# Eight-core transformer stack: attention scores by fp32 products on 32 rows per head in place of stacked bf16 parts

**Profiler page.** How to read it: one execution, slowest core, us unless ns; L and a number is a source line. 1 busy time by engine, 2 the same in 40 slices (tenths; PEclk the granted TensorE clock), 3 DMA queues, 4 the chain that set the end, 5 groups by cost and what they waited for, 6 DMA issues and landing times.

```text
span 383.6 us, 8505 instructions; the slowest of 8 cores (380.2 to 383.6 us)
## 1 busy us (share of the span) xinstructions
PE 344.1 (90%) x2770; PEld 238.8 (62%) x2770; DVE 172.4 (45%) x466; ACT 174.2 (45%) x396; POOL 35.1 (9%) x100
## 2 busy tenths in 40 slices
PE   1979989889999989999998889999999989988886
PEld 1757655667665467765686677877765567544465
DVE  1432573264448425772143323425266327777333
ACT  1475455264337623342565232226036534777342
POOL 0620100042110010000011000000010020001000
PEclk9989999999999999999899999789999999999999
DMA  6999960000000000000000000000000000000000
GB/s 158 331 304 205 355 214 2 0 3 0 0 2 3 3 0 2 2 3 0 2 1 2 1 2 0 2 0 3 1 2 2 2 0 3 3 2 2 3 0 15
DMA packets 4634, 15.63 MB, mean 41 GB/s; under 512 B 651, under 2 KB 2603, under 8 KB 3952
## 3 DMA queue, kind: packets, MB, share of 16 engines
q1 hardware_dynamic: 4592, 15.08, 13.5%
HBM read 14.95 MB, written 0.13 MB: 39 GB/s over the span
## 4 chain that ended last, share of the span: by engine, by line
PE 75%; DVE 9%; issue 7%; ACT 6%; DMA 1%; DVEq 0%; SPq 0%; ACTq 0%; POOL 0%; POOLq 0%
PE banks L383 10%; PE banks L470 8%; PE banks L654 4%; PE banks L764 4%; PE banks L564 3%; PE banks L778 3%; PE banks L799 2%; PE banks L395 2%; PE banks L388 2%; DVE maxima L945 2%; PE banks L647 2%; PE banks L1056 2%; PE banks L1109 2%; PE banks L1123 2%; PE banks L681 1%
## 5 line engine op out<-in xcount | busy, mean ns | idle before, releaser
L383 PE MATMUL banks<-constants 128*128 128x256 bf16 x541 | 74.9, 285 | 0.0
L383 PEld LDWEIGHTS banks<-constants 128*128 128x128 bf16 x541 | 55.1, 103 | 15.7 <-issue 3.3
L887 ACT ACTIVATE arena<-banks 128x512 f32<-128x512 f32 x80 | 44.8, 595 | 25.6 <-PE banks L681 21.9
L945 DVE TENSOR_REDUCE maxima<-banks 128x2 f32<-128x512 f32 x73 | 47.2, 688 | 16.4 <-PE banks L564 11.2
L564 PE MATMUL banks<-key_stacks,query_stacks 64*128 64x256 bf16 x192 | 34.5, 268 | 1.0 <-ACT query_stacks L533 0.7
L654 PE MATMUL banks<-query_stacks,key_stacks 64*128 64x256 bf16 x192 | 30.1, 266 | 4.2 <-DVE maxima L945 3.1
L654 PEld LDWEIGHTS banks<-query_stacks,key_stacks 64*128 64x128 bf16 x192 | 14.3, 94 | 17.4 <-issue 17.2
L764 PE MATMUL banks<-arena,values_and_ones 128*32 128x256 f32 (+1 forms) x304 | 22.6, 381 | 0.0
L391 ACT ACTIVATE squared_tokens<-banks 128x256 f32<-128x256 f32 x13 | 5.0, 384 | 38.0 <-PE banks L388 38.0
L470 PE MATMUL banks<-query_parts,query_selectors 128*128 128x256 bf16 x144 | 20.8, 276 | 1.2 <-DVE query_parts L443 0.6
L533 ACT ACTIVATE query_stacks<-banks 128x512 bf16<-128x512 f32 (+1 forms) x26 | 13.4, 530 | 16.6 <-PE banks L470 16.3
(11 more groups left out here) (543 smaller groups left out, 631.4 us busy)
## 6 DMA issues: line engine op xcount, KB each, us to landing
weights<-in_w SPq DMA_DIRECT2D x2, 1378.0 KB, 28.8
weights<-in_w SPq DMA_DIRECT2D x1, 1636.0 KB, 20.4
weights<-in_w SPq DMA_DIRECT2D x1, 1635.5 KB, 14.1
alibi_offsets<-in_offsets SPq DMA_DIRECT2D x2, 512.0 KB
weights<-in_w SPq DMA_DIRECT2D x1, 962.0 KB, 26.1
weights<-in_w SPq DMA_DIRECT2D x1, 961.5 KB, 24.1
key_selectors<-in_kselect SPq DMA_DIRECT2D x1, 768.0 KB, 8.8
query_selectors<-in_qselect SPq DMA_DIRECT2D x1, 768.0 KB, 8.8
```

What stands on the lines that cost most here:

```text
L383: nc.tensor.matmul(PS[:, bank, 0:T], ONES16[:, 0:128], ONES16[:, 0:T], start=True, stop=True)
L887: nc.scalar.activation(PT[:, n % 8, :], turned_bank(n), ACT.Exp, scale=scale).then_inc(heads_raised, 1)
L945: last = nc.vector.tensor_reduce(top, source.rearrange("p (q k) -> p q k", q=TT), AX.X, ALU.max)
```

**Starting point.**

| | before |
|---|---|
| time, median of 3 runs | 385.56 us (385.46 to 385.57) |
| span of the profiled execution, slowest core | 383.6 us |
| spans of all cores | 380.2 to 383.6 us |
| TensorE busy | 344.1 us (90%) |
| VectorE busy | 172.4 us (45%) |
| ScalarE busy | 174.2 us (45%) |
| GpSimd busy | 35.1 us (9%) |
| chain that ended last | PE 75%, DVE 9%, issue 7%, ACT 6% |

**Task.**

```
def _L0_xattn_ref(q, k, v, Wq, bq, Wk, bk, Wv, bv, Wo, bo):
    ...
    qh = (q @ Wq + bq).reshape(b, s, H, HD).transpose(0, 2, 1, 3)
    kh = (k @ Wk + bk).reshape(b, s, H, HD).transpose(0, 2, 1, 3)
    vh = (v @ Wv + bv).reshape(b, s, H, HD).transpose(0, 2, 1, 3)
    scores = jnp.einsum('bhqd,bhkd->bhqk', qh, kh) * scale
    causal = jnp.triu(jnp.ones((s, s), dtype=bool), k=1)
    scores = jnp.where(causal, -jnp.inf, scores)
    attn = jax.nn.softmax(scores, axis=-1)
    out = jnp.einsum('bhqk,bhkd->bhqd', attn, vh)
    ...
    return out @ Wo + bo

def _L1_xattn_ref(query, context, Wq, Wkv, Wout, mask):
    ...
    scores = jnp.einsum('bqha,bkha->bqkh', q, k)
    scores = scores + mask[None, :, :, None]
    ...

def _L3_attn_ref(inputs, Wq, bq, Wk, bk, Wv, bv, Wo, bo):
    ...
    rel = (pos[None, :] - pos[None, :].T).astype(jnp.float32)
    bias = alibi_slopes(H)[:, None, None] * rel
    scores = jnp.einsum('bhqd,bhkd->bhqk', q, k) * scale + bias[None]
    ...

def _L3_xattn_ref(...):
    ...
    attn1 = jax.nn.softmax(jnp.einsum('bhqd,bhkd->bhqk', q1, k1) * SCALE, axis=-1)
    attn2 = jax.nn.softmax(jnp.einsum('bhqd,bhkd->bhqk', q2, k2) * SCALE, axis=-1)
    diff_attn = attn1 - lambda_full * attn2
    ...

    x = x + _L0_attn_ref(_layernorm(x), ...)     # gated recurrence
    x = x + _L0_xattn_ref(_layernorm(x), ctx_1024, ctx_1024, ...)    # heads 0 to 15, causal
    x = x + _L0_ffn_ref(_layernorm(x), ...)      # 15 experts
    x = x + _L1_attn_ref(_layernorm(x), ...)     # heads 16 to 31
    x = x + _L1_xattn_ref(_layernorm(x), ctx_1024, ..., mask_SxS2_fk0)    # heads 32 to 47, mask
    x = x + _L1_ffn_ref(...); x = x + _L2_attn_ref(...); x = x + _L2_xattn_ref(...); x = x + _L2_ffn_ref(...)
    x = x + _L3_attn_ref(_layernorm(x), ...)     # heads 48 to 63, positions
    x = x + _L3_xattn_ref(_layernorm(x), ctx_1024, ctx_1024, ...)    # heads 64 to 95
    x = x + _L3_ffn_ref(...)
```

**Modification.** Queries and keys stay fp32. The weights are laid out on the host so that one fp32 product puts four heads on 32 rows each (8 used, one for minus the maximum, two for the positions of the third layer's attention); ScalarE or VectorE copies the result out of its bank, and no parts, selectors or stacks are made. A head takes four fp32 products of 32 rows and 256 columns, in different banks, issued in an order in which neighbours stand on different rows. The maxima of a group are turned in fp32 and VectorE adds them to the queries in one operation right after the group's fourth maximum, so that the turned scores need no product of their own for them. The scores run six heads ahead, over four banks each. The last group's values are weighed straight into token order, and the divisions of VectorE move behind the stage's maxima. Several fillers are fewer, and the selector tables are no longer loaded. Of the removed lines, those of the functions printed above are mostly left out here.

```diff
+ROWS, MAX_ROW, SLOPE_OF_QUERY, SLOPE_OF_KEY = 32, HD, HD + 1, HD + 2
...
+LEAD, TURN_AFTER, RAW_SLOTS = 6, 4, 8
+
...
+        def project(pe, slot):
+            side, a, quarter, bank, _ = SLOTS[slot]
+            if slot >= 1:
+                wait_for_copy_out(pe, bank, slot)
+            tokens = CTX if side != "Q" and a in OF_CONTEXT else XN
+            if side == "V":
+                for t in range(TT):
+                    out = PS[:, bank, 128 * t:128 * t + 128]
+                    if a in VALUE_BIASES:
+                        nc.tensor.matmul(out, K("ones")[0:1, :], C(VALUE_BIASES[a], 0, 128)[0:1, :], start=True, stop=False)
+                    last = nc.tensor.matmul(out, tokens[:, 128 * t:128 * t + 128], W(VALUES[a]), start=a not in VALUE_BIASES,
+                                            stop=True)
             else:
...
+                if a == WITH_ALIBI:
+                    nc.tensor.matmul(slot_at(slot), *((KEY_ROWS, KEY_POSITIONS) if side == "K" else (QUERY_ROWS, QUERY_POSITIONS)),
+                                     start=True, stop=False)
+                name = KEYS[a] if side == "K" else QUERIES[a]
+                last = nc.tensor.matmul(slot_at(slot), W(name, 128 * quarter, 128), tokens[:, :], start=a != WITH_ALIBI, stop=True)
+            last.then_inc(slots_projected, 1)
+
...
+        def rows_of(n):
+            a, quarter = quarter_of(n)
+            lo = ROWS * ((n + ROTATED[quarter]) % PER_GROUP)
+            return slice(lo, lo + ROWS)
+
...
+        def score_tile(n, part, causal, masked):
+
+            qt = 1 - part if causal else part
+            keys = keys_of_head(n)[:, 0:128] if causal and qt == 0 else keys_of_head(n)
+            return nc.tensor.matmul(score_bank(n)[:, SEQ * qt:SEQ * qt + keys.shape[1]], queries_of_head(n)[:, 128 * qt:128 * qt + 128],
+                                    keys, start=(part == 0 and not causal and not (masked and masked_by_tensor(n))),
+                                    stop=True, skip_group_check=True)
+
+        def turned_tile(n, kt, causal, masked):
+            first_query = first_query_of(kt, causal)
+            return nc.tensor.matmul(turned_bank(n)[:, T * kt + first_query:T * kt + T], keys_of_head(n)[:, 128 * kt:128 * kt + 128],
+                                    QB[rows_of(n), n // PER_GROUP % 2, first_query:T], start=(kt == 0 and not causal and not masked),
+                                    stop=True, skip_group_check=True)
 
...
+        def step(pe, first, count, i, causal, masked):
+
+
+
+            if 0 <= i - 1 < count:
+                turned_tile(first + i - 1, 1, causal, masked).then_inc(turned_scores_ready, 1)
+            if 0 <= i - 1 + LEAD < count:
+                score_tile(first + i - 1 + LEAD, 1, causal, masked).then_inc(heads_scored, 1)
+            turned, scored = first + i, first + i + LEAD
+            if 0 <= i < count:
+                if i < 4:
+                    wait_for_copy_out(pe, TURNED_BANKS[i], last_slot_of(turned))
+                wait_for_turned_slot(pe, turned_use(turned), turned)
+                if masked:
+                    put_turned_mask(turned)
                 if causal:
...
+                    put_triangles(turned_bank(turned), TURNED_TRIANGLE)
+            if i + LEAD < count:
+                if i + LEAD < 4:
+                    wait_for_copy_out(pe, SCORE_BANKS[i + LEAD], last_slot_of(scored))
+                wait_for_score_slot(pe, score_use(scored), scored)
+                if scored % PER_GROUP == 0:
+                    a, quarter = quarter_of(scored)
+                    wait_for_copy(pe, slot_of("K", a, quarter))
+                    wait_for_copy(pe, slot_of("Q", a, quarter))
+                if masked and masked_by_tensor(scored):
+                    put_mask(scored)
                 if causal:
...
+                    put_triangles(score_bank(scored), TRIANGLE)
+            if 0 <= i < count:
+                if i % PER_GROUP == 0:
+                    pe.wait_ge(queries_bounded, turned // PER_GROUP + 1)
+                turned_tile(turned, 0, causal, masked)
+            if i + LEAD < count:
+                score_tile(scored, 0, causal, masked)
+
+        def turn_maxima(pe, g):
+            wait_for_score_slot(pe, turn_use(g), PER_GROUP * g)
+            pe.wait_ge(heads_bounded, 4 * g + 4)
+            for qt in range(TT):
+                last = nc.tensor.transpose(maxima_bank(g)[:, 128 * qt:128 * qt + 128], MAXIMA[:, g % 2, qt, :], K("ident"))
+            last.then_inc(maxima_turned, 1)
 
         def weigh(pe, g, kt, causal):
...
+        def weigh_by_token(pe, n, causal):
+
+            g, j = n // PER_GROUP, n % PER_GROUP
+            if j == 0:
+                pe.wait_ge(heads_bounded, 4 * g + 4)
+            pe.wait_ge(heads_raised, n + 1)
+            for qt in range(TT):
+                tiles = range(qt + 1) if causal else range(TT)
+                for kt in tiles:
+                    last = nc.tensor.matmul(by_token(g)[:, 128 * qt + 32 * j:128 * qt + 32 * j + HD + 1],
+                                            PT[:, n % 8, T * kt + 128 * qt:T * kt + 128 * qt + 128], VA[:, kt, n % HEADS, 0:HD + 1],
+                                            start=(kt == 0), stop=(kt == tiles[-1]), skip_group_check=True)
             if j == PER_GROUP - 1:
                 last.then_inc(heads_weighed, 1)
 
...
+        def turn_weighed_pair(pe, g):
+            turn_weighed(pe, g)
+            turn_weighed(pe, g + 1).then_inc(weighed_turned, 2)
+
+        def heads_on_tensor(pe, first, count, slot, slots, causal=False, masked=False):
+            group, groups = first // PER_GROUP, count // PER_GROUP
+            last = group + groups - 1
             pe.wait_ge(values_padded, 2)
...
+            for i in range(-LEAD, 0):
+                step(pe, first, count, i, causal, masked)
+                for _ in range(2):
+                    if i >= -4 and slot < slots:
+                        project(pe, slot)
+                        slot += 1
+                if i + LEAD == TURN_AFTER:
                     turn_maxima(pe, group)
...
+            for i in range(count + 1):
+                step(pe, first, count, i, causal, masked)
+                if i % PER_GROUP == 2 and i + 2 < count:
+                    turn_maxima(pe, group + i // PER_GROUP + 1)
+                if i % PER_GROUP == 3 and i >= 7:
+                    weigh(pe, group + i // PER_GROUP - 1, 0, causal)
+                if i % PER_GROUP == 0 and i >= 8:
+                    weigh(pe, group + i // PER_GROUP - 2, 1, causal)
+                if i == (count - 1 if count == HEADS else count - 4):
+                    turn_weighed_pair(pe, group)
+                if count > HEADS and i == count - 2:
+                    turn_weighed_pair(pe, group + 2)
+            if count > HEADS:
+                turn_weighed_pair(pe, group + 4)
+            weigh_by_token(pe, PER_GROUP * last, causal)
+            turn_weighed(pe, last - 1).then_inc(weighed_turned, 1)
+            for j in range(1, PER_GROUP):
+                weigh_by_token(pe, PER_GROUP * last + j, causal)
 
 
...
-        def split_maxima_by_gpsimd(pool, g):
-            parts = MAXIMA[:, g % 2]
-            pool.wait_ge(heads_bounded, 4 * g + 4)
-            for i in range(2):
-                pool.wait_ge(maxima_split, 2 * g + i)
-                nc.gpsimd.tensor_tensor(parts[:, :, i + 1, :], parts[:, :, i, :], top16(parts[:, :, i, :]),
-                                        ALU.subtract).then_inc(maxima_split, 1)
+        def bound_queries(dve, g):
+
+            a, quarter = quarter_of(PER_GROUP * g)
+            dve.wait_ge(maxima_turned, g + 1)
+            if g >= 2:
+                dve.wait_ge(turned_scores_ready, 4 * g - 4)
+            nc.vector.tensor_tensor(QB[:, g % 2, :], maxima_bank(g), Q[:, a % 2, quarter, :], ALU.add).then_inc(queries_bounded, 1)
 
...
         def heads_on_vector(dve, first, count, masked=False, causal=False):
-            last = (first + count) // 4 - 1
+            group, last = first // PER_GROUP, (first + count) // PER_GROUP - 1
+            if first == 0:
+                dve.wait_ge(maxima_cleared, 1)
             for i in range(count):
                 maxima(dve, first + i, masked, causal)
-                if i == 3:
-                    split_maxima(dve, first // 4)
-                if i % 4 == 2 and i >= 18:
-                    divide(dve, (first + i - 18) // 4)
-            copy_rows_by_vector(dve, last)
-            copy_weighed_by_vector(dve, last - 2)
-            divide(dve, last - 3)
+                if i % PER_GROUP == 3:
+                    bound_queries(dve, group + i // PER_GROUP)
+            for g in range(group, last - 1 if count == HEADS else last - 3):
+                divide(dve, g)
             copy_weighed_by_vector(dve, last - 1)
-            for g in range(last - 2, last + 1):
-                divide(dve, g)
+            if count > HEADS:
```

(101 more changed lines are left out.)

855 lines of the change are left out of this document (251 added, 604 removed), and 4 rows, old and new, of the table WEIGHTS.

**Predicted.** The prediction took TensorE and the serial lead-in to bound the attentions: 385.6 - 18 - 7 + 6 + 2 = 368.6 us, the last 2 for masks added by VectorE and less filler. Predicted 369 us, 8 in 10 between 359 and 384.

**After the run.** New time over old: 1.290, so slower.

The changed kernel takes 498.05 us (495.56 to 523.07, 6 runs) against 385.44 us (384.92 to 385.57, 6 runs): 1.290 times as long, interval 1.284 to 1.295. Its eight cores differ from each other in the granted clock (0.81 to 0.87 on average), because the clock falls at different moments on them; that spread belongs to the finding. The profile is of an execution of 497.34 us.

What follows compares the result with a forecast made beforehand.

Steps and rivals of the forecast that it cites:

- Selector products and separate projections gone, 18 us off the ramps: Attentions, mostly ramps: 48 fp32 products, 20.6 us instead of 40.1 us; no separate projections or query splitting; 18 us saved.
- Last groups weighed straight into token order, 7 us saved: Last group of each of five stages: no copy, turn or splitting of maxima; estimated 1.5 us each, 7 us saved.
- Products on different rows overlap, 0.55 us per head: Score products: a head's four, 1.72 us one after another, overlap to near 0.55 us per head, 2.2 us per group.
- A group costs 3.8 us in the loop, 6 us lost: Attention loops: VectorE needs 3.8 us per group, including 0.65 us idle while TensorE turns maxima; 6 us given back.
- The strongest other side: overlap only two at a time, 400 us: Only two overlap or weight loads queue: 1.3 us more per group, 24 groups, 400 us; any slowdown over 0.2%: 0.12.

**Why the prediction was wrong.**

The forecast was 369 us, faster; the kernel took 498.05 us instead of 385.44. The main cause is that TensorE ran at half its clock (1.2 GHz) through the causal attention and through all or the second half of the masked one; that the clock could fall is a step that the forecast did not have at all. It fell where one head's fp32 products stood alone, on 32 of 128 rows: in the lead, the products of a stage ahead of its loop, on one core 0.5 us behind it, and in the drain, the products behind the loop, each time between triangle or mask products. Of 108 us that the attention stages gained on the slowest core, 76 are in these two: 29.7 to 61.9 us and 39.7 to 84.0 us.

What shows that it is the clock: in the changed kernel itself the masked loop took 21.3 us on a core that still had the full clock and 35.4 us on one that had lost it. With the maxima of the group before turned, which takes a wait out, the whole masked attention took 52.7 us on a core that kept the clock and 83.8 us on one that lost it, and with the triangle products moved ahead of the four score products the causal one took 36.3 us and 55.7 us in the same way.

What shows that the rows decide: with every score product on all 128 rows, and no product added, moved or removed, the clock fell in no lead, loop or drain (it was 0.96 to 0.97 on average instead of 0.81 to 0.87) and the kernel took 483.5 us, less than the change itself, although no two score products could overlap any more. In the other direction, fillers in the lead of a plain stage, which left one head's products alone between them, made the clock fall there on six of eight cores. What shows that it was not the fillers taken out: with the fillers between stages put back the kernel took 503.9 us.

How it happens: the triangle or mask products, on the full array, stand between the second halves of one step's heads and the first halves of the next. Products overlap only up to them. In the loop two run at a time instead of four, on 64 rows; in the lead and the drain a step has one head only, and its two products, on the same 32 rows, run one after another. Once the clock had fallen, the pairs of the loop did not bring it back. That they take it down by themselves is not shown: on four of eight cores the masked loop ran on pairs at full clock to its end. Nor is one head at a time the whole condition. With the triangles moved ahead, two heads' products ran side by side in the causal lead, and the clock fell there or within 0.8 us of its end on six cores; with the maxima of the group before turned, three cores kept it through a masked drain with one head at a time. One or two groups of 32 rows at work is where it can fall.

In the profile this reads as TensorE busy for 25.00 of 25.00 us at a granted clock of 0.50. The Trainium skill, page "TensorE: Matmul & The Clock Gate", section "What's actually happening", says that a clock gate sets the rate by how busy TensorE has recently been. The trace agrees if busy is taken as rows at work; it doesn't if busy is read from the records, which covered 12.00 of the 12.00 us of the masked lead before the clock fell there.

Step by step:

- *Selector products and separate projections gone, 18 us off the ramps.* The products shrank from 40.1 to 29.1 us where 20.6 were said, and norm to first score takes 16.5 us less over the five stages. But the lead, from first score to first turned score, takes 13.7 us more (31.0 to 44.7): projections now stand inside it, and with triangles or masks one head's products run one after another. In the masked lead TensorE's records leave no idle time at all (12.00 of 12.00 us). Net 3 us: over-sized by 15.
- *Last groups weighed straight into token order, 7 us saved.* Nothing was saved. In the plain 16-head stage that ran it almost wholly at full clock, last turned score to last reciprocal takes 5.1 us against 5.0 before. Each product of 9 columns needs a weight load of 128 columns, and the loads (31.4 us in the page of the slowest core) take as long as the products (31.2 us). On that core they mostly run at half the clock, and the five stretches took 40.8 us against 25.2: wrong in sign.
- *Products on different rows overlap, 0.55 us per head.* Right in kind where nothing stands between them, though sized low: four took 0.71 us from first start to last end in the last stage, against 4 x 0.43 us one by one. The Trainium skill, page "TensorE: Matmul & The Clock Gate", section "Measured speedup vs the span model", lists 3.07 times for four products of 32 rows and 512 columns; here, at 256 columns, 1.72 / 0.71 is 2.4 times. Wrong where a triangle or mask stands between them.
- *A group costs 3.8 us in the loop, 6 us lost.* It took 5.04 us at full clock. Three plain loops took 53.8 us against 39.5, 14.3 us more at full clock. Most of it is the wait at the fourth maximum: with the maxima of the group before turned instead, a group took 4.11 us and the three loops 44.1 us. My sum had VectorE waiting for TensorE's turn; it had not TensorE waiting 0.9 us for the fourth maximum, nor the weighings (0.57 us each) that stand between the next scores and so hold up VectorE twice by 0.52 us.
- *The strongest other side: overlap only two at a time, 400 us.* Two at a time is what the loops of two attentions did, but it was priced at full clock, and the leads and drains, with one head at a time, were not in it.

What stays open is the exact split. Fillers that held the clock in the causal and masked attention, at a price of about 21 us of their own, brought the kernel to 463.6 us, so half the clock costs at least 34 us. An estimate from the two comparisons of cores above, 31 us for the masked and 19 us for the causal attention, puts it at 50 us for these two alone, and in the plain ones it adds 13 us (147.5 against 134.1 us on a core that kept it longer), mostly in their drains and tails. The rest of the 108 us, roughly 45 us, is the new order at full clock, of which 14 us lie in the three plain loops. Why one core of eight kept the clock in the same causal attention is not explained by any run. No run separates fully how many rows work from the short gaps that come with fewer of them (a step of the causal lead took 1.05 us, and 0.76 us on all rows), though a plain loop with more idle time, 3.44 of 17 us, kept the clock.

**What to carry to other kernels.**

Before products are cut to 32 or 64 rows, count how many really stand side by side in each stretch, the lead and the drain above all, masks, transposes and fillers between them included: with one or two at a time the overlap is lost, and the clock can fall and stay down through the loop behind it. Read PEclk beside the busy share; 100% busy at 0.50 is half a TensorE. A filler helps only where it splits no set of products that run together: two to four per step cost 18 us in a stage of 35 us, at full clock.

**What the runs showed of the hardware.**

- On the slowest core TensorE's clock fell to half at 51.8 us and 198.6 us, in leads that its records covered (1.97 of 2.00 us around the first, 12.00 of 12.00 us ahead of the second), and stayed there for 58 and 75 us, into the fillers and full-array products of the next norm.
- Four of eight cores ran the masked loop, with two products of 32 rows at a time, at full clock for all of its 21.3 us, and lost it 2.7 us into the drain, where one head's products stand alone.
- The same products on 128 instead of 32 rows, one after another, held the clock at 1.00 in both loops and in every lead and drain.
- Two fp32 products of 256 columns took 1.13 us on the same 32 rows and 0.70 us on different rows.
- Two cores of one execution, with the same instructions, differed by 31 us in one stage, the one at full clock, the other at half.
